# Last group norm by tile, three tanh additions and one mix addition on GpSimd

## The chip, the cores and the metric

The kernel runs on one core of a Trainium2 chip. The metric is the device time of one execution in microseconds, median of three runs. All numbers of single instructions come from one profiled execution.

## The reference, cut to what matters

The input x is 16 images of 16x16 positions with 128 channels, f32. Two blocks are added to it, each behind a group norm `_gn` (32 groups of 4 channels, moments over an image):

```python
x = x + _L0_conv_ref(_gn(x), ...)        # image norm, q/k/v, attention over the 16 rows of an image, wo, residual
x = x + jnp.tanh(jnp.einsum('btsd,do->btso', _gn(x), W) + b)
```

The change concerns the second line for the second half of the images: its norm (channel moments, group means, squared deviations of the channel means, group variance, root, factor and shift), its dense product, tanh and the sum.

## The kernel before

The program is written by hand for each engine, in a fixed order, with semaphores between engines. The 16 images are worked in two halves of 8 (h = 0, 1). Half h is a matrix of 128 channels by 2048 columns (16 positions w, by 8 images, by 16 rows), worked as 4 tiles of 512 columns (k = 0 to 3, 4 positions w each). "Part" 0 is tiles 0 and 1, part 1 is tiles 2 and 3; an image's share of a part is 128 columns in 8 runs of 16.

The last stretch, which the change touches, goes like this before:

- `mixed(1)` on TensorE (L503) makes four mix tiles in PSUM. VectorE adds each to `base` and writes `x1T[1]` (`add_attention`, L683); after two tiles it takes the statistics of the eight images for that part (`image_stats`, L609), then the channel moments (`channel_moments`, L615).
- TensorE makes group means (`group_means`, L454), VectorE the deviations and their square (`squared_deviations`, L621 to L623), TensorE the group variance (`group_variance`, L459), VectorE adds the terms (`variances`, L628), ScalarE takes the root (`roots`, L355), VectorE the reciprocal and shift (`factors`, L644, L646).
- `normalise(1, x1T, x1hat, 1)` is split by image: VectorE images 0 to 3 (L650), ScalarE 4 and 5 (L361), GpSimd 6 and 7 (L298), part 0 first, then part 1. TensorE waits for a whole part (`wait_normalised`).
- Meanwhile the first half's dense product (L513) gets its tanh on ScalarE (L329), VectorE adds x1T to it (`add_tanh`, L691, four times), TensorE transposes the sum into the output's layout (`output_natural`, L420, tiles named "o"), ScalarE (tiles 0, 1; L331) and VectorE (tiles 2, 3; `output_copy`, L695) copy it out of PSUM, and SP stores it.
- ScalarE loads the root's table (L400) behind the first half's tanh, copies output tile 0, takes the root, loads the tanh table (L403), and then starts its pieces of the last norm.
- The second half's result: x1 is transposed (`x1_natural`, L420), a bias product (`dense_bias`, L521) opens a bank, four dense products of a tile close it (`dense`, L527), ScalarE applies tanh, VectorE adds (`result`, L701), SP stores.

PSUM has six banks in a ring and two of their own. `take_bank` makes TensorE wait until the previous contents of a bank have been read. The bank of second-half tile 2 (`y`, 1, 2) held output tile 2 before, and that of tile 3 held output tile 3; both are emptied by VectorE's `output_copy`. Bank 0 of the ring serves mix tile 2 and then the first transposed x1 tile.

VectorE's order at the end: moments, tanh addition 0, squares, addition 1, variances, addition 2, factors, part 0 of the norm, addition 3, part 1, output copies and results. GpSimd does nothing between the first half's norm (to about 44.6 us) and its share of the last one.

Of the kernel before, what the change touches and what calls it, by code (L numbers as in the profile page):

```python
# [22 lines left out]
ALU = mybir.AluOpType  # L23
# [8 lines left out]
TW = 4  # L32
# [9 lines left out]
KP = K // PARTS  # L42

O_ACT = range(0, 2)
SHARES = [[(range(0, 4), range(4, 6), range(6, BH)), (range(0, 5), range(5, BH), ())],
          [(range(0, 2), range(2, 5), range(5, BH)), (range(0, 4), range(4, 6), range(6, BH))]]
RING = 6
# [22 lines left out]
def build(nc, x, vectors, weights, bias, out):  # L70
# [4 lines left out]
    with ExitStack() as ctx:  # L75
# [3 lines left out]
        def sem(name):  # L79
            return ctx.enter_context(nc.semaphore(name))  # L80
# [82 lines left out]
        base_factors_done, base_done, xsum_done = sem("base_factors_done"), sem("base_done"), sem("xsum_done")  # L163

        mask_done = sem("mask_done")
        sum_done, o_dve_read = sem("sum_done"), sem("o_dve_read")
        s_psum, max_done, exp_done = sem("s_psum"), sem("max_done"), sem("exp_done")
        probs_done, pT_psum, pT_done = sem("probs_done"), sem("pT_psum"), sem("pT_done")

        def tile(t, k):  # L170
            return t[:, k * TN:(k + 1) * TN]
# [4 lines left out]
        def of_image(t, b):  # L176

            return t[:, :].rearrange("c (w b h) -> c w b h", w=W, b=BH)[:, :, b, :]

        def of_part(t, b, part):  # L180

            return of_image(t, b)[:, part * WP:(part + 1) * WP, :]

        def factor(n, h):

# [11 lines left out]
        def bank_read(stage, h, k):  # L197

            if stage == "o":
                return (read["o"], k + 1) if k in O_ACT else (o_dve_read, k + 1 - len(O_ACT))  # L200
            return read[stage], (k + 1 if stage == "x1" else tile_no(h, k))

        def pieces(h, k):
# [4 lines left out]
        def tile_no(h, k):  # L208
            return K * h + k + 1
# [20 lines left out]
        def _(pool):  # L230
# [8 lines left out]
            def constants():  # L239

                pool.memset(idle[:, :], 0.0).then_inc(idle_done, 1)  # L241
                step(pool.memset(ident[:, :], 0.0))
                pool.affine_select(out=ident[:, :], in_=ident[:, :], compare_op=ALU.not_equal, fill=1.0, base=0,
                                   pattern=[[-1, C]], channel_multiplier=1).then_inc(consts, 1)
                pool.memset(ones[:, :], 1.0)
                pool.memset(ones3[:, :], 1.0)
                pool.memset(minus_half[:, :], -0.5)
                pool.memset(mask[:, :], 0.0)
                step(pool.memset(mean_of_group[:, :], 1.0 / GROUP))
                for t, size, fill in ((mean_of_group, GROUP, 0.0), (mask, H, OFF_BLOCK)):  # L250
                    view = t[:, :].rearrange("p (g j) -> p g j", j=size)
                    step(pool.affine_select(out=view, in_=view, compare_op=ALU.is_ge, fill=fill, base=0,
                                            pattern=[[-size, C // size], [0, size]], channel_multiplier=1))
                    last = pool.affine_select(out=view, in_=view, compare_op=ALU.is_ge, fill=fill, base=size - 1,
                                              pattern=[[size, C // size], [0, size]], channel_multiplier=-1)
                last.then_inc(consts, 1)
# [37 lines left out]
            def normalise(n, src, to, h):  # L294
                pool.wait_ge(shift_done[n][h], 1)
                for part in range(PARTS):
                    for b in SHARES[n][h][2]:
                        last = pool.tensor_scalar(of_part(to[h], b, part), of_part(src[h], b, part), factor(n, h)[:, b:b + 1],  # L298
                                                  shift[n][h][:, b:b + 1], ALU.mult, ALU.add)
                    last.then_inc(norm_pool[n][h], 1)  # L300

            constants()
            scaled_weights()
            wide_vector()
# [2 lines left out]
                sum_over_w(h)  # L307
                residual(h)
            inverse_root(0)
            for h in range(HALVES):  # L310
                normalise(1, x1T, x1hat, h)

        @block.scalar
        def _(act):
# [37 lines left out]
            def roots(n, h):  # L352
                act.wait_ge(var_done[n][h], 1)
                cols = slice(0, 2 * BH if n == 0 else BH)
                act.activation(rstd[n][h][:, cols], var[n][h][:, cols], ACT.Sqrt).then_inc(rstd_done[n][h], 1)  # L355

            def normalise(n, src, to, h, parts=range(PARTS)):
                act.wait_ge(shift_done[n][h], 1)
                for part in parts:
# [2 lines left out]
                                              bias=shift[n][h][:, b:b + 1], scale=factor(n, h)[:, b:b + 1])  # L362
                    last.then_inc(norm_act[n][h], 1)

            def exponentials(h):
                act.wait_ge(max_done, h + 1)
                act.activation(probs[h][:, :], scores[h][:, :], ACT.Exp, bias=row[h][:, 1:2], scale=SCALE,
                               accum_out=row[h][:, 2:3]).then_inc(exp_done, 1)
# [27 lines left out]
            probs_out(1)  # L396
            evacuate("v", v_nat, 1, range(3, K))
            normalise(1, x1T, x1hat, 0)
            evacuate("y", th, 0)
            act.preload_act_table(ACT.Sqrt)  # L400
            evacuate("o", y_nat, 0, O_ACT[:1])
            roots(1, 1)
            act.preload_act_table(ACT.Tanh)  # L403
            normalise(1, x1T, x1hat, 1)
            evacuate("o", y_nat, 0, O_ACT[1:])
            evacuate("y", th, 1)

# [1 line left out]
        def _(pe):  # L409
# [51 lines left out]
            def wait_normalised(n, h, k):  # L461
# [3 lines left out]
                if SHARES[n][h][2]:  # L465
                    pe.wait_ge(norm_pool[n][h], part)

            def queries(h):
                for k in range(K):
                    wait_normalised(0, h, k)  # L470
                    o = take_bank("q", h, k)
                    pe.matmul(o[:, :], AM[:, 0:C], tile(xhat[h], k), start=True, stop=True).then_inc(made["q"], 1)  # L472
# [31 lines left out]
                    last.then_inc(made["mix"], 1)  # L504

            def x1_natural(h, k):
                pe.wait_ge(read["mix"], tile_no(h, k))
                transposes("x1", x1T, h, k)

            def dense_transposed(h, k):  # L510
# [2 lines left out]
                pe.matmul(o[:, :], w_sb[:, W1], tile(x1hat[h], k), start=True, stop=True).then_inc(made["y"], 1)  # L513

            def output_natural(h, k):
                pe.wait_ge(sum_done, k + 1)
                transposes("o", th, h, k)

            def dense_bias(h, k):
# [2 lines left out]

            def dense(h, k):
                o = bank("y", h, k)
                wait_normalised(1, h, k)
                for i in range(TW):
                    last = pe.matmul(col(o, i), col(x1hat[h], TW * k + i), w_sb[:, W1], start=False, stop=(i == TW - 1))  # L527
                last.then_inc(made["y"], 1)
# [46 lines left out]
            for k in range(K):  # L575
                dense_transposed(0, k)
            x1_natural(1, 0)
            x1_natural(1, 1)
            group_means(1, 1)
            x1_natural(1, 2)  # L580
            output_natural(0, 0)
            group_variance(1, 1)
            output_natural(0, 1)
            x1_natural(1, 3)
            dense_bias(1, 0)
            output_natural(0, 2)
            pe.wait_ge(var_done[1][1], 1)
            dense_bias(1, 1)
            dense(1, 0)
            dense(1, 1)  # L590
            output_natural(0, 3)
            dense_bias(1, 2)
            dense(1, 2)
# [4 lines left out]
        def _(dve):  # L598
# [55 lines left out]
            def normalise(n, src, to, h, parts=range(PARTS)):  # L654
                dve.wait_ge(shift_done[n][h], 1)
                for part in parts:
                    normalise_images(n, src, to, h, part, SHARES[n][h][0]).then_inc(norm_dve[n][h], 1)

            def base_factors(h):

                a, r = base_affine[h], rstd[0][h]
                dve.scalar_tensor_tensor(a[:, 0, :], r[:, 0:BH], 1.0, ones[:, 0:BH], ALU.add, ALU.mult)
                step(dve.scalar_tensor_tensor(a[:, 1, :], group_mv[0][h][:, :, 0], -1.0, r[:, 0:BH], ALU.mult, ALU.mult))
                dve.wait_ge(AM_done, 1)
                dve.scalar_tensor_tensor(a[:, 1, :], a[:, 1, :], cv[:, 0:1], ones[:, 0:BH], ALU.add, ALU.mult).then_inc(base_factors_done, 1)
# [12 lines left out]
            def add_attention(h):  # L678

                dve.wait_ge(base_done, h + 1)  # L680
                for k in range(K):
                    dve.wait_ge(made["mix"], tile_no(h, k))
                    last = dve.tensor_tensor(tile(x1T[h], k), bank("mix", h, k)[:, :], tile(base[h], k), ALU.add)  # L683
                    last.then_inc(read["mix"], 1)
                    if k % KP == KP - 1:
                        dve.wait_ge(read["mix"], tile_no(h, k))
                        image_stats(1, x1T, h, k // KP)

            def add_tanh(h, k):
                dve.wait_ge(read["y"], tile_no(h, k))  # L690
                dve.tensor_tensor(tile(th[h], k), tile(x1T[h], k), tile(th[h], k), ALU.add).then_inc(sum_done, 1)  # L691

            def output_copy(h, k):
                dve.wait_ge(made["o"], k + 1)
# [65 lines left out]
            normalise(1, x1T, x1hat, 0)  # L760
            add_attention(1)
            channel_moments(1, 1)
            add_tanh(0, 0)
            squared_deviations(1, 1)
            add_tanh(0, 1)
            variances(1, 1)
            add_tanh(0, 2)
            factors(1, 1)
            normalise(1, x1T, x1hat, 1, range(0, 1))
            add_tanh(0, 3)  # L770
            normalise(1, x1T, x1hat, 1, range(1, PARTS))
            output_copy(0, 2)
            result(1, 0)
            output_copy(0, 3)
# [24 lines left out]
```

## Time and profile before

| | before |
|---|---|
| median of 3 runs | 66.48 us (66.46 to 66.65) |
| the profiled execution | 66.75 us |
| its span, first to last instruction | 65.0 us |
| TensorE matmul / weight load | 57.2 / 44.7 us busy |
| VectorE | 47.9 us busy |
| ScalarE | 36.9 us busy |
| GpSimd | 31.5 us busy |
| chain that ended last | TensorE 50%, VectorE 27%, ScalarE 10%, DMA 5% |
| granted TensorE clock | 0.997 of 2.4 GHz |

In the rows of the trace, PE is TensorE, PEld its weight load, DVE is VectorE, ACT is ScalarE, POOL is GpSimd, SP the engine that issues the DMAs; L is a line of the kernel. Consecutive instructions of one kind are merged into one row with their count. The instructions of an engine overlap by some tens of nanoseconds, so a series is a little shorter than its pieces. The shares of busy time are means over stages with different limits; what a step is worth is read from the stage it stands in.

### The profile page before, as it was taken

Reading aid. Unit: us, or ns where it says so; the run is one execution under the profiler, and the core shown is the slowest. Engines: PE = TensorE matmul, PEld = TensorE weight load, DVE = VectorE, ACT = ScalarE, POOL = GpSimd, SP = SyncE. Lnnn points to the kernel's source line nnn. Section 1 sums busy time; section 2 is a strip of 40 time slices with the busy share of each in tenths; the row PEclk is TensorE's granted clock in tenths of the full one; section 3 lists DMA queues with packets and bytes.
Section 4 is the critical chain, followed back from the end, with each engine's and each line's share of the span. In section 5 each row is a group of like instructions: output and inputs, shape, how many; then the busy total and the mean of one; then the engine's idle time right before and its main releaser. Section 6 shows DMA issues by size and latency. Waiting matters only on the chain.

```text
span 65.0 us, 1202 instructions
## 1 busy us (share of the span) xinstructions
PE 57.2 (88%) x375; PEld 44.7 (69%) x376; DVE 47.9 (74%) x200; ACT 36.9 (57%) x77; POOL 31.5 (48%) x57
## 2 busy tenths in 40 slices
PE   1999958699999999999999999999999999799600
PEld 0339646495548799899845999999943785687500
DVE  0038999689799679977999434645999999987440
ACT  0703737419988089976057300979548879982500
POOL 5870030109899899202998999794000006800000
PEclk9999999999999999999999999999999999999998
DMA  0589991000000000000000000000000004039962
GB/s 0 140 299 296 303 381 76 0 0 5 0 10 0 0 0 0 0 0 5 0 0 10 5 0 0 0 0 0 0 0 0 5 0 161 5 150 329 328 244 84
DMA packets 2749, 4.61 MB, mean 71 GB/s; under 512 B 435, under 2 KB 694, under 8 KB 2742
## 3 DMA queue, kind: packets, MB, share of 16 engines
q1 hardware_dynamic: 2592, 4.52, 20.4%
q8 instruction: 3, 0.05, 0.4%
q14 instruction: 4, 0.03, 0.1%
q10 hardware_dynamic: 150, 0.01, 0.1%
HBM read 2.43 MB, written 2.10 MB: 70 GB/s over the span
## 4 chain that ended last, share of the span: by engine, by line
PE 50%; DVE 27%; ACT 10%; DMA 5%; issue 2%; ACTq 1%; DVEq 1%
DVE stats L609 12%; PE ring L490 11%; PE own L479 9%; PE ring L503 8%; PE ring L472 5%; DMA b<-bias_dram 5%; PE ring L527 3%; DVE mv L615 3%; PE own L527 3%; DVE x1T L683 3%; ACT xhat L361 2%; PE ring L420 2%; ACT L403 2%; ACT xT L331 1%; PE own L454 1%
## 5 line engine op out<-in xcount | busy, mean ns | idle before, releaser
L298 POOL TENSOR_SCALAR x1hat<-x1T,rstd,shift 128x128 f32<-128x128 f32 x10 | 5.1, 527 | 9.9 <-DVE shift L646 9.9
L286 POOL TENSOR_SCALAR base<-xT,base_affine 128x256 f32<-128x256 f32 x16 | 8.6, 562 | 0.2
L479 PEld LDWEIGHTS own<-xhat,qT 128*128 128x128 f32 x64 | 7.8, 192 | 1.0 <-issue 1.0
L479 PE MATMUL own<-xhat,qT 128*128 128x128 f32 x64 | 8.4, 280 | 0.0
L490 PE MATMUL ring<-AM,xhat 128*128 128x128 f32 x64 | 7.9, 278 | 0.0
L503 PE MATMUL ring<-probsT,v_nat 128*128 128x128 f32 x64 | 7.6, 277 | 0.0
L490 PEld LDWEIGHTS ring<-AM,xhat 128*128 128x128 f32 x64 | 7.5, 193 | 0.0
L323 ACT ACTIVATE qT<-ring,u_kq 128x512 f32<-128x512 f32 x8 | 5.4, 692 | 3.5 <-PE ring L472 3.5
L472 PE MATMUL ring<-xhat,AM 128*128 128x512 f32 x16 | 7.3, 597 | 0.1
L503 PEld LDWEIGHTS ring<-probsT,v_nat 128*128 128x128 f32 x64 | 7.3, 192 | 0.0
L534 PE MATMUL ring<-idle 128*128 128x512 bf16 x16 | 6.1, 510 | 1.4 <-POOL idle L241 1.4
L683 DVE TENSOR_TENSOR x1T<-ring,base 128x512 f32<-128x512 f32 x8 | 5.3, 689 | 2.5 <-PE ring L503 2.2
L609 DVE BATCH_NORM_STATS2 stats<-xT 128x6 f32<-128x128 f32 x32 | 6.7, 274 | 0.4 <-ACT xT L331 0.4
L275 POOL TENSOR_TENSOR base<-xhat 128x1024 f32<-128x1024 f32 x2 | 4.7, 2360 | 4.3 <-ACT xhat L361 4.3
L609 DVE BATCH_NORM_STATS2 stats<-x1T 128x6 f32<-128x128 f32 x32 | 6.6, 279 | 0.1
L331 ACT COPY xT<-ring 128x512 f32<-128x512 f32 x8 | 4.5, 597 | 3.3 <-PE ring L420 3.0
L650 DVE TENSOR_SCALAR xhat<-xT,rstd,shift 128x128 f32<-128x128 f32 x18 | 5.8, 387 | 0.1
L420 PE MATMUL ring<-ident,x_nat 128*128 128x128 f32 x32 | 5.3, 313 | 0.1
L420 PEld LDWEIGHTS ring<-ident,x_nat 128*128 128x128 f32 x32 | 4.6, 169 | 1.0 <-issue 0.4
L472 PEld LDWEIGHTS ring<-xhat,AM 128*128 128x128 f32 x16 | 2.9, 190 | 3.4 <-issue 3.2
L331 ACT COPY v_nat<-ring 128x512 f32<-128x512 f32 x8 | 4.5, 581 | 1.2 <-PE ring L490 1.0
L534 PEld LDWEIGHTS ring<-idle 128*128 128x128 bf16 x17 | 2.1, 131 | 3.3 <-issue 1.7
(113 smaller groups left out, 100.9 us busy)
## 6 DMA issues: line engine op xcount, KB each, us to landing
x_nat<-x_dram SPq DMA_DIRECT2D x8, 256.0 KB, 5.6
out_dram<-y_nat SPq DMA_DIRECT2D x7, 256.0 KB, 2.8
w_sb<-weights_dram SPq DMA_DIRECT2D x1, 320.0 KB, 5.6
out_dram<-y_nat SPq DMA_DIRECT2D x2, 128.0 KB, 2.1
vec<-vectors_dram ACTq DMA_DIRECT2D x1, 3.5 KB, 3.8
b<-bias_dram ACTq DMA_DIRECT2D x1, 1.5 KB
```

Of the source, the lines that this page charges most:

```text
L286: last = pool.tensor_scalar(of_image(base[h], b), of_image(xT[h], b), base_affine[h][:, 0, b:b + 1], base_affine[h][:, 1, b:b + 1], ALU.mu ...
L323: ins = act.activation(tile(to[h], k), bank(stage, h, k)[:, :], ACT.Identity, bias=u_kq[:, 0:1])
L331: ins = act.copy(tile(to[h], k), bank(stage, h, k)[:, :])
L420: last = pe.transpose(col(out_t, i), col(src[h], TW * k + i), ident[:, :])
L472: pe.matmul(o[:, :], AM[:, 0:C], tile(xhat[h], k), start=True, stop=True).then_inc(made["q"], 1)
L479: pe.matmul(o, col(qT[h], w), col(xhat[h], w), start=(w == 0), stop=(w == W - 1))
L490: last = pe.matmul(col(o, i), col(xhat[h], TW * k + i), AM[:, C:2 * C], start=True, stop=True)
L503: last = pe.matmul(col(o, i), col(v_nat[h], TW * k + i), probsT[h][:, :], start=True, stop=True)
L534: pe.matmul(o[:, :], idle[:, 0:P], idle[:, :], start=True, stop=True)
L609: last = dve.bn_stats(stats[n][h][:, b, part, :], of_part(src[h], b, part))
L650: last = dve.tensor_scalar(of_part(to[h], b, part), of_part(src[h], b, part), factor(n, h)[:, b:b + 1], shift[n][h][:, b:b + 1], ALU.mult, ...
L683: last = dve.tensor_tensor(tile(x1T[h], k), bank("mix", h, k)[:, :], tile(base[h], k), ALU.add)
```

## The change

- VectorE no longer adds mix tile 2 of the second half. ScalarE copies that tile from PSUM to x1T (after its share of the first half's last norm), GpSimd adds `base` to it in place, and VectorE waits for GpSimd (`pool_added`) before the statistics of part 1.
- GpSimd makes tanh additions 0 to 2 of the first half; VectorE keeps addition 3, now behind the variances.
- The last norm goes in three steps: tile 0 (VectorE 5 images, GpSimd 3, ScalarE none), tile 1, and part 1 (VectorE 4, ScalarE 2, GpSimd 2 in each). An image's share of a tile is 64 columns. TensorE waits by step.
- TensorE's order: group means ahead of the second x1 transposition, group variance ahead of the third; output tile 0 behind them; output tile 2 behind the products of tiles 0 and 1, next to output tile 3. ScalarE takes the root ahead of output tile 0's copy.

```diff
+SUM_POOL = range(0, 3)
+K_POOL = 2
+LAST_SHARES = [(range(0, 5), (), range(5, BH)), (range(0, 4), range(4, 6), range(6, BH)), (range(0, 4), range(4, 6), range(6, BH))]
...
+        def of_step(t, b, i):
+            first, last = ((0, TW), (TW, WP), (WP, W))[i]
+            return of_image(t, b)[:, first:last, :]
...
+            if stage == "mix" and h == 1:
+                return (mix_copied, 1) if k == K_POOL else (read["mix"], K + k + 1 - (k > K_POOL))
...
+            def add_tanh(h, k):
+                pool.wait_ge(read["y"], tile_no(h, k))
+                pool.tensor_tensor(tile(th[h], k), tile(x1T[h], k), tile(th[h], k), ALU.add).then_inc(sum_pool, 1)
...
-            for h in range(HALVES):
-                normalise(1, x1T, x1hat, h)
+            normalise(1, x1T, x1hat, 0)
+            pool.wait_ge(mix_copied, 1)
+            pool.tensor_tensor(tile(x1T[1], K_POOL), tile(x1T[1], K_POOL), tile(base[1], K_POOL), ALU.add).then_inc(pool_added, 1)
+            for k in SUM_POOL:
+                add_tanh(0, k)
+            last_normalise(x1T, x1hat)
...
             normalise(1, x1T, x1hat, 0)
+            act.wait_ge(made["mix"], tile_no(1, K_POOL))
+            act.copy(tile(x1T[1], K_POOL), bank("mix", 1, K_POOL)[:, :]).then_inc(mix_copied, 1)
             evacuate("y", th, 0)
             act.preload_act_table(ACT.Sqrt)
+            roots(1, 1)
             evacuate("o", y_nat, 0, O_ACT[:1])
-            roots(1, 1)
             act.preload_act_table(ACT.Tanh)
-            normalise(1, x1T, x1hat, 1)
+            last_normalise(x1T, x1hat)
...
+            def wait_last_normalised(k):
+                i = min(k, KP)
+                pe.wait_ge(norm_dve[1][1], i + 1)
+                if i:
+                    pe.wait_ge(norm_act[1][1], i)
+                pe.wait_ge(norm_pool[1][1], i + 1)
...
             x1_natural(1, 0)
+            group_means(1, 1)
             x1_natural(1, 1)
-            group_means(1, 1)
+            group_variance(1, 1)
             x1_natural(1, 2)
             output_natural(0, 0)
-            group_variance(1, 1)
+            dense_bias(1, 0)
+            pe.wait_ge(var_done[1][1], 1)
+            dense_bias(1, 1)
             output_natural(0, 1)
             x1_natural(1, 3)
-            dense_bias(1, 0)
-            output_natural(0, 2)
-            pe.wait_ge(var_done[1][1], 1)
-            dense_bias(1, 1)
             dense(1, 0)
             dense(1, 1)
+            output_natural(0, 2)
             output_natural(0, 3)
...
             add_attention(1)
             channel_moments(1, 1)
-            add_tanh(0, 0)
             squared_deviations(1, 1)
-            add_tanh(0, 1)
             variances(1, 1)
-            add_tanh(0, 2)
+            add_tanh(0, 3)
             factors(1, 1)
-            normalise(1, x1T, x1hat, 1, range(0, 1))
-            add_tanh(0, 3)
-            normalise(1, x1T, x1hat, 1, range(1, PARTS))
+            last_normalise(x1T, x1hat)
```

In `add_attention(1)` VectorE skips tile 2 and waits for `pool_added` behind tile 3. `last_normalise` on VectorE, GpSimd and ScalarE runs through `LAST_SHARES`, step by step, image by image, and counts a semaphore up once a step.

## Rows read from the trace of the kernel before

**Rows 1.** The chain of waits, 50 to 65 us: start, length, engine, tile, line.

```profile
50.79 0.72 DVE mv L615 x8
...
51.56 0.39 PE own L454 x2
51.95 0.93 PE ring L420 x8
...
52.91 0.59 ACT y_nat L331
...
53.62 1.28 ACT L403
...
54.92 0.89 ACT x1hat L361 x2
...
55.90 2.02 PE own L527 x16
57.92 0.44 PE ring L420 x4
...
60.08 1.10 PE ring L527 x8
```

**Rows 2.** Timeline of VectorE, 41 to 65 us: start, length, then the instruction.

```profile
47.79 1.29 DVE L683 TENSOR_TENSOR x1T<-ring,base 128x512 f32<-128x512 f32 x2
...
51.99 0.16 DVE L621 TENSOR_TENSOR spread<-mv,own 128x8 f32<-128x8 f32 x1
...
52.27 0.17 DVE L623 TENSOR_TENSOR spread<-spread 128x8 f32<-128x8 f32 x1
...
54.15 1.17 DVE L650 TENSOR_SCALAR x1hat<-x1T,rstd,shift 128x128 f32<-128x128 f32 x4
...
58.39 0.69 DVE L695 COPY y_nat<-ring 128x512 f32<-128x512 f32 x1
```

**Rows 3.** Timeline of VectorE, 28.4 to 34.2 us.

```profile
28.72 0.23 DVE L665 SCALAR_TENSOR_TENSOR base_affine<-base_affine,cv,ones 128x8 f32<-128x8 f32 x1
...
32.75 1.29 DVE L683 TENSOR_TENSOR x1T<-ring,base 128x512 f32<-128x512 f32 x2
```

**Rows 4.** Timeline of ScalarE, 41 to 65 us.

```profile
43.98 2.42 ACT L361 ACTIVATE x1hat<-x1T,shift,rstd 128x128 f32<-128x128 f32 x6
48.03 0.69 ACT L329 ACTIVATE th<-ring,vec 128x512 f32<-128x512 f32 x1 [1.64 <-PE ring L513]
...
51.31 1.28 ACT L400 ACT_TABLE_LOAD   x1
```

**Rows 5.** Timeline of GpSimd, 28.4 to 34.2 us.

```profile
32.89 1.27 POOL L278 TENSOR_TENSOR base<-base 128x512 f32<-128x512 f32 x1
```

**Rows 6.** Timeline of TensorE, 41 to 65 us.

```profile
50.41 1.04 PE L420 MATMUL ring<-ident,x1T 128*128 128x128 f32 x8
...
58.29 0.38 PE L521 MATMUL ring<-b_rows,ones 3*128 3x512 bf16 x1
```

**Rows 7.** Timeline of GpSimd, 19.3 to 22.1 us.

```profile
19.42 2.08 POOL L278 TENSOR_TENSOR base<-base 128x512 f32<-128x512 f32 x2
21.58 0.46 POOL L279 TENSOR_TENSOR xsum<-base 128x128 f32<-128x128 f32 x1
```

**Rows 8.** Timeline of VectorE, 19.3 to 22.1 us.

```profile
20.83 0.70 DVE L665 SCALAR_TENSOR_TENSOR base_affine<-base_affine,cv,ones 128x8 f32<-128x8 f32 x1
...
21.71 0.34 DVE L623 TENSOR_TENSOR spread<-spread 128x8 f32<-128x8 f32 x1
```

**Rows 9.** Timeline of VectorE, 37.5 to 38 us.

```profile
37.77 0.18 DVE L623 TENSOR_TENSOR spread<-spread 128x8 f32<-128x8 f32 x1
```

**Rows 10.** Timeline of GpSimd, 37.5 to 38 us.

```profile
37.21 1.10 POOL L286 TENSOR_SCALAR base<-xT,base_affine 128x256 f32<-128x256 f32 x2
```

**Rows 11.** Timeline of GpSimd, 41 to 65 us.

```profile
54.21 2.43 POOL L298 TENSOR_SCALAR x1hat<-x1T,rstd,shift 128x128 f32<-128x128 f32 x4 [9.62 <-DVE shift L646]
```

**Rows 12.** Windows, 11.0 to 11.9 us: length, busy and count by engine, PEclk, DMA, GB/s.

```profile
11.00:11.90 0.90, 0.08 (x2) 0.06 (x1) 0.72 (x8) 0.90 (x4) 0.37 (x1) 1.00 0.00 0
```

More of the change, by code:

```diff
@@ L165, in build @@
         mask_done = sem("mask_done")
-        sum_done, o_dve_read = sem("sum_done"), sem("o_dve_read")
+        sum_dve, sum_pool, o_dve_read = sem("sum_dve"), sem("sum_pool"), sem("o_dve_read")
+        mix_copied, pool_added = sem("mix_copied"), sem("pool_added")
         s_psum, max_done, exp_done = sem("s_psum"), sem("max_done"), sem("exp_done")
@@ L300, in normalise, with last_normalise @@
                     last.then_inc(norm_pool[n][h], 1)
+            def last_normalise(src, to):
+                pool.wait_ge(shift_done[1][1], 1)
+                for i, shares in enumerate(LAST_SHARES):
+                    for b in shares[2]:
+                        last = pool.tensor_scalar(of_step(to[1], b, i), of_step(src[1], b, i), factor(1, 1)[:, b:b + 1],
+                                                  shift[1][1][:, b:b + 1], ALU.mult, ALU.add)
+                    last.then_inc(norm_pool[1][1], 1)
+            def add_tanh(h, k):
+                pool.wait_ge(read["y"], tile_no(h, k))
+                pool.tensor_tensor(tile(th[h], k), tile(x1T[h], k), tile(th[h], k), ALU.add).then_inc(sum_pool, 1)
             constants()
@@ L363, in normalise, with last_normalise @@
                     last.then_inc(norm_act[n][h], 1)
+            def last_normalise(src, to):
+                act.wait_ge(shift_done[1][1], 1)
+                for i, shares in enumerate(LAST_SHARES):
+                    if shares[1]:
+                        for b in shares[1]:
+                            last = act.activation(of_step(to[1], b, i), of_step(src[1], b, i), ACT.Identity,
+                                                  bias=shift[1][1][:, b:b + 1], scale=factor(1, 1)[:, b:b + 1])
+                        last.then_inc(norm_act[1][1], 1)
             def exponentials(h):
@@ L506, in x1_natural @@
             def x1_natural(h, k):
-                pe.wait_ge(read["mix"], tile_no(h, k))
+                if k == K_POOL:
+                    pe.wait_ge(pool_added, 1)
+                else:
+                    pe.wait_ge(*bank_read("mix", h, k))
                 transposes("x1", x1T, h, k)
@@ L515, in output_natural @@
             def output_natural(h, k):
-                pe.wait_ge(sum_done, k + 1)
+                if k in SUM_POOL:
+                    pe.wait_ge(sum_pool, k + 1)
+                else:
+                    pe.wait_ge(sum_dve, 1)
                 transposes("o", th, h, k)
@@ L524, in dense @@
                 o = bank("y", h, k)
-                wait_normalised(1, h, k)
+                wait_last_normalised(k)
                 for i in range(TW):
@@ L657, in normalise, with last_normalise @@
                     normalise_images(n, src, to, h, part, SHARES[n][h][0]).then_inc(norm_dve[n][h], 1)
+            def last_normalise(src, to):
+                dve.wait_ge(shift_done[1][1], 1)
+                for i, shares in enumerate(LAST_SHARES):
+                    for b in shares[0]:
+                        last = dve.tensor_scalar(of_step(to[1], b, i), of_step(src[1], b, i), factor(1, 1)[:, b:b + 1],
+                                                 shift[1][1][:, b:b + 1], ALU.mult, ALU.add)
+                    last.then_inc(norm_dve[1][1], 1)
             def base_factors(h):
@@ L681, in add_attention @@
                 for k in range(K):
+                    if (h, k) == (1, K_POOL):
+                        continue
                     dve.wait_ge(made["mix"], tile_no(h, k))
@@ L685, in add_attention @@
                     if k % KP == KP - 1:
-                        dve.wait_ge(read["mix"], tile_no(h, k))
+                        dve.wait_ge(*bank_read("mix", h, k))
+                        if h == 1 and k > K_POOL:
+                            dve.wait_ge(pool_added, 1)
                         image_stats(1, x1T, h, k // KP)
@@ L690, in add_tanh @@
                 dve.wait_ge(read["y"], tile_no(h, k))
-                dve.tensor_tensor(tile(th[h], k), tile(x1T[h], k), tile(th[h], k), ALU.add).then_inc(sum_done, 1)
+                dve.tensor_tensor(tile(th[h], k), tile(x1T[h], k), tile(th[h], k), ALU.add).then_inc(sum_dve, 1)
             def output_copy(h, k):
```

## The prediction, made before the change was run

> **What bounds the kernel now.** I read the chain of waits first, from its end backwards, and only then the timelines of the engines that stand in it. After 50.8 us the chain passes through one unit of work after another, and every one is late because the one ahead of it was [rows 1]: channel moments on VectorE until 51.51, the group means on TensorE at 51.56, eight transposes behind them until 52.88, ScalarE's copy of output tile 0 at 52.91, the table load for tanh at 53.62 to 54.90, two pieces of the last norm on ScalarE until 55.81, and from 55.90 a TensorE that hardly stops. Two things are to be seen there. First, the last norm is gated by ScalarE: VectorE begins its own pieces at 54.15 [rows 2], ScalarE only at 54.92, and the two tile products that need them run from 55.90 to 57.92. Second, what comes after 57.92 is a fixed line: four transposes (0.44), then the bias and the product of the last two tiles. Whatever enters that line or delays its head is paid in full.
>
> **The change, step by step.**
>
> *Moments.* VectorE loses one addition of a mix tile to x1T. Two of them take 1.29 [rows 2, 3] and one VectorE pass over a tile of that size in PSUM 0.69 [rows 2], so 0.60 goes: the moments end at 50.91. The cover for what ScalarE and GpSimd do in its place: ScalarE ends six norm pieces at 46.40 and then idles to 48.03 [rows 4], so the copy of 0.59 [rows 1] fits from about 46.3 to 46.9; GpSimd's addition of 128x512 is priced by the nearest row at 1.27 [rows 5], ending at about 48.3 with a tenth for the hand-over; VectorE needs it after its own next addition, at 47.79 + 0.69 = 48.48. Spare 0.2. A VectorE addition with one operand in PSUM stood beside such a GpSimd addition (two in 1.29, as elsewhere) [rows 2, 3, 5], so these don't disturb each other.
>
> *Group means.* They move ahead of one set of transposes. Eight transposes took 1.04 from 50.41 [rows 6], so four are issued by about 50.9, and the product starts at 50.91 + 0.05 = 50.96, done 0.39 later at 51.35 [rows 1]. VectorE's difference follows 0.04 later at 51.39, and the square of it 0.28 after that (51.99 to 52.27) [rows 2], at **51.67**. So far 0.60 is won.
>
> *Where the square lands.* GpSimd's three tanh additions start when the first tanh tile exists, 48.03 + 0.69 = 48.72 [rows 4], plus 0.1: three times 1.27 gives 48.82 to 50.09, 51.36 and 52.63. The square, an instruction with two operands in SBUF, falls into the third. The trace shows what that does: beside GpSimd's two additions, which end at 21.50 [rows 7], a tiny VectorE operation with two SBUF operands took 0.70 and ended at 21.53 [rows 8], where it takes 0.23 when GpSimd is idle [rows 3]; and the square itself, begun at 21.71 beside an addition that ends at 22.04 [rows 7], took 0.34 and ended at 22.05 [rows 8], against 0.17 [rows 2]. I therefore put its end at 52.65, where before it ended at 52.44. The 0.60 that was won is gone, and 0.21 with it. Behind the square wait the variances, the fourth tanh addition and the factors on VectorE, and TensorE, which has the variance product next in its order.
>
> The Trainium skill has this as a rule (SBUF — State Buffer, section "Who interferes with whom"): a VectorE instruction with two SBUF inputs and a GpSimd instruction that reads SBUF exclude each other, and the one that begins second waits until the first has finished. The two waits above agree with it, 0.70 and 0.34 long; by the rule the sum stays as it is, and without it the square would be done at 51.84, which is the second rival below.
>
> One row speaks against certainty: a square begun at 37.77, just as GpSimd went from one one-operand piece to the next (two in 1.10 from 37.21), took 0.18 [rows 9, 10]. Beginning close to the seam, it got in.
>
> *Variance product and output tile 0.* Before, TensorE did tile 0 of the first output ahead of the variance product, and ScalarE copied it at 52.91, while VectorE was still at the variances [rows 1, 2]. Now the order is variance product, four transposes of x1, four of output tile 0. The variance product starts at 52.65 + 0.05 = 52.70, and what follows it is as long as what followed the group means: 51.56 to 52.88 is 1.32 for a small product and eight transposes [rows 1]. So tile 0 is made at 54.02 and copied from 54.05 to 54.64, **1.14 later than before**. The root now runs ahead of that copy, which gains nothing, because the copy stands between it and the table load.
>
> *Last norm.* The table load (1.28) ends at 55.94, ScalarE starts at 55.96. Two pieces of 64 columns replace two of 128, which took 0.89 [rows 1]. Half of that, 0.45, is the lower bound. But 512 columns of a copy take 0.59 [rows 1], so 64 columns less can hardly save more than 0.07 a piece: I take 0.78, until 56.74. VectorE starts at about 54.3 (54.15 and at most the 0.21 of the square) with five pieces, four of 128 having taken 1.17 [rows 2]; GpSimd has three, four of 128 having taken 2.43 [rows 11]. With GpSimd's pieces between 0.30 and 0.61, taken as 0.45, the first tile product starts at about 55.75 and ends at about 56.75. The second waits for ScalarE: 56.74 + 0.10 (55.81 to 55.90) [rows 1], and with 1.10 for eight products [rows 1] ends at 57.94. Before: 57.92. The early start of the first tile buys nothing.
>
> *The line to the end.* Output tile 2 was transposed before the tile products; now it comes after them, beside tile 3. Its bank is the one that the next bias product writes, and VectorE must empty it first: 0.44 for the transposes, 0.04, 0.69 for VectorE's copy [rows 1, 2], 0.05 back. The bias product starts 1.22 after the tile products, where before it started at 58.29, 0.37 after them [rows 6]: **0.85 more**. Tile 3's transposes lie within that wait; the second bias finds its bank empty (two more VectorE operations of about 0.6 end 2.4 after the tile products, TensorE arrives at 2.7). What is behind (ScalarE's tanh, the results, SP's stores, each store still after its own result) shifts whole.
>
> **Sum.** -0.60 (addition) + 0.81 (square) + 0.93 (tile 0 and so the table load, at 1.14 instead of 0.21) - 1.12 (one-tile wait and shorter pieces in place of the whole part: tile products end 0.02 late instead of 1.14) + 0.85 = **+0.87**. The profiled execution took 66.75 for a span of 65.0, so 67.62; it stood 0.27 above the median of 66.48, which becomes **67.35**.
>
> Bounds: GpSimd additions at 1.27 to 1.35 apart move the square's end from 52.6 to 52.9; ScalarE's pieces 0.45 to 0.89; GpSimd's pieces at 0.61 would hold the first tile product until 56.2 and the second to 57.2. Together -0.3 to +0.35 around the sum: 67.05 to 67.7.
>
> **Rivals.**
>
> *The square gets in at the seam.* If the third tanh addition begins after 51.67, the square is done at 51.84, tile 0 is copied at 53.24, ScalarE's pieces are done at 55.93. Then VectorE's fourth tanh addition, also with two SBUF operands, waits for the third one of GpSimd until about 52.96, ends at 53.56, and the last norm starts 0.53 later (as from the root's end at 53.62 to 54.15) [rows 1, 2], at 54.1. With GpSimd's three pieces at 0.30 to 0.45 the first tile product starts at 55.15 to 55.6 and the second ends 2.02 later [rows 1], 0.75 to 0.30 ahead of 57.92. With the 0.85 of the end: +0.10 to +0.55, 66.6 to 67.0. It takes a delay of 0.31 over two additions. For it: the row at 37.77; against it: the rows of such additions have steady lengths.
>
> *No exclusion at all* (the long rows between 20 and 22 us had another cause): the square ends at 51.84, the root starts behind the table load that ends at 52.59 [rows 4], takes about 0.2, the norm starts 0.53 later at 53.3, and ScalarE alone gates the second tile product: at 56.03, ending at 57.13; +0.85 - 0.79 = +0.06. With ScalarE pieces at half price it ends 0.38 earlier, at 66.16: **faster**. The point that decides is whether the square ends before 52.0. Against it stand two rows that end within 0.03 of GpSimd's.
>
> *TensorE loses its clock* while it waits for the square, idle from about 51.7 to 52.70. The products and transposes up to tile 0 would take twice as long, +1.0 or more: 68.4. Against it: in a stretch of 0.90 in which it worked 0.08, the granted clock stayed at 1.00, 2.4 GHz [rows 12].
>
> **Chances.** Forecast 0.68; square at the seam 0.13; no exclusion 0.09; clock 0.04; something that I don't see 0.06. The range from 66.4 to 67.75 leaves out the faster end of the no-exclusion case, the clock and half of the unseen. A measurement of this kernel can tell about 0.3% (0.2 us) from no change. Faster by more than that: part of the no-exclusion case and of the unseen, 0.08. Within: a little of the seam case and the rest of the no-exclusion case, 0.12. Slower: 0.80.
>
> **What the profile after would show.** The moments end at 50.9; the square (L623's successor) takes about 1 us and ends with GpSimd's third tanh addition; TensorE is idle for about 1 us from 51.7; ScalarE copies output tile 0 at about 54.05 and its norm starts at about 55.95; the first tile product at 55.75, the second's end at 57.9; the bias product of the third tile waits for VectorE's copy of output tile 2. I am wrong if the square takes 0.17, if tile 0 is copied before 53.5, or if that bias product finds its bank empty.

## The result and the profile after

| | before | after |
|---|---|---|
| median of 4 runs | 66.56 us (66.46 to 67.67) | 67.95 us (67.45 to 68.41) |
| ratio after to before | | 1.021, 95% interval 1.012 to 1.030 |
| ratio, second measurement (experiment e6) | | 1.009, 95% interval 1.004 to 1.015 |
| profiled execution | 66.75 | 68.41 |
| its span | 65.0 | 66.7 |
| first mix addition of the second half (start) | 44.56 | 44.57 |
| last product's end | 61.16 | 61.95 |
| last result's end | 62.45 | 63.23 |
| SP's wait for the last store | 1.7 | 2.5 |

The change makes the kernel slower. Forecast were 67.35 and a range up to 67.75; the measured median lies above the range. The ratios leave out executions more than 1.5% longer than the fastest of their kernel; the medians hold all of them. The table shows where the two profiled executions part: to the last result they differ by 0.78 us (forecast 0.87), and behind it by another 0.9, for which the forecast had nothing. The profiled execution is the slowest of the four after the change; the others have no trace.

Timeline of VectorE after the change (start, length, instruction), which answers to [rows 2]:

```profile
47.80 0.69 DVE L745 TENSOR_TENSOR x1T<-ring,base 128x512 f32<-128x512 f32 x1
48.53 1.64 DVE L661 BATCH_NORM_STATS2 stats<-x1T 128x6 f32<-128x128 f32 x8
50.20 0.71 DVE L667 BATCH_NORM_AGGREGATE mv<-stats 128x2 f32<-128x12 f32 x8
...
51.69 0.86 DVE L675 TENSOR_TENSOR spread<-spread 128x8 f32<-128x8 f32 x1
53.03 0.17 DVE L680 SCALAR_TENSOR_TENSOR var<-own,group_mv 128x8 f32<-128x8 f32 x1 [0.48 <-PE own L498]
53.11 0.68 DVE L755 TENSOR_TENSOR th<-x1T,th 128x512 f32<-128x512 f32 x1
...
54.14 3.16 DVE L715 TENSOR_SCALAR x1hat<-x1T,rstd,shift 128x64 f32<-128x64 f32 x13
58.33 0.69 DVE L759 COPY y_nat<-ring 128x512 f32<-128x512 f32 x1 [1.02 <-PE ring L459]
```

The moments end at 50.91, 0.60 earlier than before, and the square (L675, an operation of 8 columns) takes 0.86 instead of 0.17. GpSimd's timeline shows what it stands beside; its three additions end at 52.53, the square at 52.55:

```profile
46.96 1.27 POOL L336 TENSOR_TENSOR x1T<-x1T,base 128x512 f32<-128x512 f32 x1 [2.36 <-ACT x1T L437]
48.81 3.72 POOL L324 TENSOR_TENSOR th<-x1T,th 128x512 f32<-128x512 f32 x3 [0.59 <-ACT th L357]
54.21 3.24 POOL L318 TENSOR_SCALAR x1hat<-x1T,rstd,shift 128x64 f32<-128x64 f32 x7 [1.69 <-DVE shift L698]
```

ScalarE's timeline, which answers to [rows 1, 4]: the root stands at 53.23, the copy of output tile 0 at 53.95 (52.91 before), the tanh table at 54.56 (53.62 before), the norm at 55.85 (54.92 before):

```profile
51.32 1.28 ACT L439 ACT_TABLE_LOAD   x1
53.23 0.21 ACT L383 ACTIVATE rstd<-var 128x8 f32<-128x8 f32 x1 [0.62 <-DVE var L680]
53.95 0.58 ACT L359 COPY y_nat<-ring 128x512 f32<-128x512 f32 x1 [0.52 <-PE ring L459]
54.56 1.28 ACT L442 ACT_TABLE_LOAD   x1
55.85 1.54 ACT L398 ACTIVATE x1hat<-x1T,shift,rstd 128x64 f32<-128x64 f32 x4
```

TensorE's timeline, which answers to [rows 1, 6]: it waits 0.75 for the square, runs the products of tiles 0 and 1 from 55.61 to 57.85 (55.90 to 57.92 before), and the bias product of tile 2 waits until 59.07 (58.29 before) for VectorE's copy:

```profile
52.60 0.39 PE L498 MATMUL own<-spread,mean_of_group 128*128 128x8 f32 x2 [0.75 <-DVE spread L675]
...
55.61 2.24 PE L579 MATMUL own<-w_sb,x1hat 128*128 128x128 f32 x16
57.69 1.04 PE L459 MATMUL ring<-ident,th 128*128 128x128 f32 x8
59.07 0.38 PE L573 MATMUL ring<-b_rows,ones 3*128 3x512 bf16 x1 [0.35 <-DVE y_nat L759]
...
60.79 1.16 PE L579 MATMUL ring<-w_sb,x1hat 128*128 128x128 f32 x8
```

Windows behind the last result after the change (length, busy time and count by engine, granted clock, DMA share, GB/s): the stores run at 200 to 370 GB/s until 64.9, and then for another microsecond at 20 to 25, a sixteenth of the 373 of the first window, with a DMA share of 0.06 to 0.07: one of the 16 DMA engines is late, and the end waits for it.

```profile
62.90:63.40 0.50, 0.00 (x0) 0.00 (x0) 0.33 (x1) 0.00 (x0) 0.00 (x0) 1.00 1.04 373
...
64.40:64.90 0.50, 0.00 (x0) 0.00 (x0) 0.00 (x0) 0.00 (x0) 0.00 (x0) 1.00 0.63 211
64.90:65.40 0.50, 0.00 (x0) 0.00 (x0) 0.00 (x0) 0.00 (x0) 0.00 (x0) 0.98 0.07 25
65.40:65.90 0.50, 0.00 (x0) 0.00 (x0) 0.00 (x0) 0.00 (x0) 0.00 (x0) 0.50 0.06 20
```

### The profile page after: what moved, and what is told of

Read it like the earlier page. It is cut to its first block, busy times and chain, and to the rows that moved or that the text cites. A ratio compares the mean times of both kernels' runs of the same rounds, so it can differ in the third digit from the quotient of the medians.

```text
span 66.7 us, 1212 instructions
## 1 busy us (share of the span) xinstructions
PE 57.8 (87%) x375; PEld 45.1 (68%) x376; DVE 46.8 (70%) x201; ACT 37.1 (56%) x78; POOL 37.4 (56%) x64
## 4 chain that ended last, share of the span: by engine, by line
PE 61%; DVE 20%; ACT 5%; DMA 5%; issue 2%; ACTq 1%; DVEq 1%
PE ring L549 11%; PE ring L536 11%; PE own L525 8%; DVE stats L661 7%; PE ring L562 5%; PE ring L518 5%; DMA b<-bias_dram 5%; PE ring L459 4%; PE own L579 3%; PE ring L579 3%; ACT xhat L389 2%; DVE mv L667 2%; PE own L498 2%; DVE spread L675 2%; ACT xT L359 1%
## 5 line engine op out<-in xcount | busy, mean ns | idle before, releaser
L745 DVE TENSOR_TENSOR x1T<-ring,base 128x512 f32<-128x512 f32 x7 | 4.7, 690 | 2.8 <-PE ring L549 2.5
L702 DVE TENSOR_SCALAR xhat<-xT,rstd,shift 128x128 f32<-128x128 f32 x18 | 5.3, 358 | 0.1
L318 POOL TENSOR_SCALAR x1hat<-x1T,rstd,shift 128x64 f32<-128x64 f32 (+1 forms) x7 | 3.2, 477 | 1.7 <-DVE shift L698 1.7
```

Source lines behind the costliest of these rows:

```text
L702: last = dve.tensor_scalar(of_part(to[h], b, part), of_part(src[h], b, part), factor(n, h)[:, b:b + 1], shift[n][h][:, b:b + 1], ALU.mult, ...
```

## The experiments

Executions reach the first mix addition of the second half at 44.3 to 47.7 us, the kernel before alone at 44.6 to 47.7, so the traces are compared from the start of that addition: the columns "last product" and "last result" are counted from it. Up to the last result this measure repeats within 0.02 us. The last column measures the tail, what comes behind the last result.

| kernel | square took | last product | last result | SP's wait for the last store |
|---|---|---|---|---|
| before | 0.17 | 16.60 | 17.88 | 1.7 |
| e5, e11: before again | 0.17, 0.17 | 16.60, 16.60 | 17.88, 17.88 | 1.7, 2.1 |
| e4: before without two stores | 0.17 | 16.61 | 17.88 | 1.8 |
| after | 0.86 | 17.38 | 18.66 | 2.5 |
| e6, e10: after again | 0.88, 0.86 | 17.40, 17.38 | 18.68, 18.66 | 1.8, 2.5 |
| e1: third addition after the square | 0.17 | 17.19 | 18.47 | 1.8 |
| e2: output tile 2 early | 0.86 | 16.86 | 18.14 | 2.6 |
| e3: after without two stores | 0.86 | 17.38 | 18.66 | 2.0 |
| e8: output tile 0 early | 0.86 | 17.17 | 18.44 | 1.7 |
| e7: three repairs | 0.17 | 16.09 | 17.37 | 1.7 |
| e9: three repairs, copy first | 0.17 | 15.82 | 17.10 | 2.7 |

Theories for the compute part: *exclusion* (VectorE's operation with two SBUF operands waits out GpSimd's addition) against another cause for the long square. For the tail, the long wait for the last store: the *store queue* (the late store of output tile 2 bunches the stores, so that they queue) against *chance* (the late DMA engine comes and goes with the execution).

**e1: the square without its neighbour.**

```diff
             def add_tanh(h, k):
                 pool.wait_ge(read["y"], tile_no(h, k))
+                if k == 2:
+                    pool.wait_ge(spread_done[1][1], 1)
```

> The changed kernel, but GpSimd's third tanh addition waits until VectorE's square is done. Exclusion theory (a VectorE operation with two SBUF operands and a GpSimd addition can't run together): the square takes 0.17 us instead of 0.86 and ends at 51.86 us instead of 52.55; the variance product starts at 51.9, output tile 0 is copied at 53.3 instead of 53.95, ScalarE's last norm starts at 55.2 instead of 55.85. But VectorE's fourth tanh addition, issued at 52.4, now meets the third one of GpSimd (about 51.95 to 53.2) and ends near 53.9, so the last norm on VectorE starts at 54.2 as now, the first tile product at 55.6 as now, and the second ends only 0.15 earlier: about 0.15 us off the time. Rival (the square was long for another reason): it still takes 0.86.

The square took 0.17, and the fourth tanh addition, now beside the third, 1.40 instead of 0.68. VectorE and then GpSimd, e1 (start, length, instruction):

```profile
53.11 0.17 DVE L677 TENSOR_TENSOR spread<-spread 128x8 f32<-128x8 f32 x1
53.76 0.17 DVE L682 SCALAR_TENSOR_TENSOR var<-own,group_mv 128x8 f32<-128x8 f32 x1 [0.48 <-PE own L500]
53.84 1.40 DVE L757 TENSOR_TENSOR th<-x1T,th 128x512 f32<-128x512 f32 x1
```
```profile
53.42 1.27 POOL L326 TENSOR_TENSOR th<-x1T,th 128x512 f32<-128x512 f32 x1 [0.69 <-DVE spread L677]
```

GpSimd's addition ends at 54.69, VectorE's 0.55 later at 55.24. Exclusion holds, and the wait moved to the next operation with two SBUF operands: the last product comes 0.19 earlier (expected 0.15), not 0.69. What VectorE did there with one SBUF operand was not held up: in the changed kernel its statistics took 1.64 beside GpSimd's additions (48.53), as long as in the kernel before, where GpSimd idled.

**e2: output tile 2 ahead of the last products.**

```diff
             x1_natural(1, 3)
+            output_natural(0, 2)
             dense(1, 0)
             dense(1, 1)
-            output_natural(0, 2)
             output_natural(0, 3)
```

> The changed kernel with output tile 2 transposed ahead of the products of tiles 0 and 1 again, as in the kernel before. Both theories: VectorE's copy of it is done by 57.9, the third tile's bias product starts right behind output tile 3, at about 58.45 instead of 59.07, and the last result is 0.6 us earlier. Store-queue theory (the late store of output tile 2 bunches six stores, so the last one lands later behind its issue): the last store also lands about 2.1 us behind its issue instead of 2.6 to 3.4, together -1.1 us, about 66.8. Straggler theory (the long landings are chance): -0.6 us, about 67.3, with the same spread as the changed kernel.

The last product comes 0.52 earlier (expected 0.6): the bias product no longer waits, but output tile 3 now waits for ScalarE's copy of tile 1, whose bank it takes. TensorE, e2:

```profile
55.96 2.11 PE L579 MATMUL own<-w_sb,x1hat 128*128 128x128 f32 x16
58.22 0.63 PE L459 MATMUL ring<-ident,th 128*128 128x128 f32 x4 [0.15 <-ACT y_nat L359]
58.78 0.39 PE L573 MATMUL ring<-b_rows,ones 3*128 3x512 bf16 x1
```

The store of tile 2 left early, and still SP waited 2.6 for the last store. The time, 1.019 times the kernel before (1.003 to 1.035), is too wide an interval to see 0.5 us.

**e3 and e4: without the stores of output tiles 2 and 3**, e3 from the changed kernel, e4 from the one before:

```diff
-            for h, k in ((0, 0), (0, 1), (0, 2), (1, 0), (0, 3), (1, 1), (1, 2), (1, 3)):
+            for h, k in ((0, 0), (0, 1), (1, 0), (1, 1), (1, 2), (1, 3)):
```

> The changed kernel without the stores of output tiles 2 and 3 of the first half (that half of the first eight images' output is not written). The compute stays as it is: the last product at 61.95, the last store issued at 63.3. Store-queue theory: the queue is empty ahead of the last stores, which land 2.0 us behind their issue; span 65.4 to 65.6, about 67.2 us, runs within 0.2 of each other. Straggler theory: 67.5 to 68.4 as with all stores.

> The kernel before without the stores of output tiles 2 and 3 of the first half (not written). Store-queue theory: its queue already had a pause between 61.5 and 62 us, so the last store lands as before, 66.3 to 66.5 us. If landings are longer in any kernel by chance alone, it shows the same spread as the kernel before.

e3 took 67.39 to 68.19 us, 1.017 times before (1.003 to 1.031), where the store-queue theory expected about 67.2 within 0.2; e4 measured 1.000 (0.995 to 1.005). With a quarter of the stores gone the time stayed, as far as these intervals show, so the number of stores alone doesn't explain the 0.9. In its one profile e3 waited 2.0 for its last store, not 2.5.

**e5, e6, e10, e11: both kernels again, unchanged.**

> The kernel before once more, for the profile of a second execution. From the first mix addition of the second half (44.56 us in the first profile) to the last product's end 16.60, to the last result 17.88, as in the first profile and within 0.03. Chance theory of the tail: the stretch from the last store's issue to its last packet (1.46 in the first profile, 1.72 with two stores fewer) differs by some tenths, with the moment at which the 16 KB instruction packet of queue q8 comes (54.6 us in the first, 63.05 in the other). Queue theory: it stays at 1.5 whatever that packet does.

> The changed kernel once more, with five rounds. The stretch from the first mix addition to the last product's end is 17.38 and to the last result 18.66 again. Chance theory: the last packets come 1.5 us behind the last issue if the 16 KB instruction packet comes before 60 us, and 2.5 if it comes among the stores; mean time about 0.8 to 1.4 above the kernel before. Queue theory: 2.5 in every execution, and 1.4 or more in the mean. My forecast of +0.87 holds for the compute part in both.

> The changed kernel, a third profile for the tail. Chance theory: 18.66 to 18.68 from the first mix addition to the last result; from the last issue to the last packet 1.5 if the 16 KB packet of queue q8 comes before 60 us, 2.0 to 2.6 if it comes between 61 and 62.5. Against it: 2.0 or more with an early packet, or 1.5 with one between 61 and 62.5.

> The kernel before, a third profile for the tail, on the same chip. Chance theory: 17.88 to the last result; 1.5 from the last issue to the last packet with an early 16 KB packet, about 1 us more if it comes between 60 and 62. If the packet were a matter of the changed program, it would come near 54.6 here a third time.

The compute part repeats to 0.02. The tail doesn't, in either kernel. SP's wait for the last store in the changed kernel (first profile, e6, e10) and in the kernel before (e11):

```profile
SPq L79 <- DMA out_dram<-y_nat: 2.5, 1, 2.5
```
```profile
SPq L79 <- DMA out_dram<-y_nat: 1.8, 1, 1.8
```
```profile
SPq L79 <- DMA out_dram<-y_nat: 2.5, 1, 2.5
```
```profile
SPq L75 <- DMA out_dram<-y_nat: 2.1, 1, 2.1
```

So e6, with the same bunched stores as the first profile, has no late engine: bunching alone does not make the long wait. What goes with the late engine is a single 16 KB packet of q8, a queue that the profile marks "instruction". In the changed kernel's first profile it came at 61.87 us and took 0.95, among the stores; in e10 at 61.62; in e6 at 54.13, ahead of them. DMA view, window 61.5 to 63 us of the changed kernel and 53.5 to 55.5 us of e6 (packets, MB, share of 16 engines):

```profile
q1 hardware_dynamic: 253, 0.47, 96.1%
q8 instruction: 1, 0.02, 4.0%
```
```profile
q1 hardware_dynamic: 64, 0.13, 17.2%
q8 instruction: 1, 0.02, 3.7%
```

In the kernel before it came at 54.58 and 54.59 (waits 1.7, 1.7) and once, in e11, at 60.09 among the stores (2.1; 0.4 more, where about 1 was expected). So the packet isn't a matter of the changed program alone. In the other profiles it came at 61.48 in e2 and 61.20 in e3 (waits 2.6 and 2.0), at 63.05 in e4 (1.8), and at 59.03, 58.07 and 54.42 in e1, e8 and e7 (1.8, 1.7, 1.7).

With all stores and the packet within 2.3 us ahead of the last store's issue the wait was 2.5 to 2.6 (after, e10, e2); with two stores fewer and the packet as late it was 2.0 and 1.8 (e3, e4). So how full the queue is may still set what a late packet costs, and the kernel before was not seen with all its stores and a packet as late.

The packet isn't the whole story either: in e11 and in e9 one DMA issue of SP also took 1.2 us instead of 0.33, and e9 waited 2.7 with a packet at 57.54, four microseconds ahead of its last store. In e9 it was not one engine that was late: all 16 were still busy between 63.0 and 63.5 (share 0.95), with the last store issued at 61.55. Both long issues, and one of 0.84 in e10, began while the packet was under way (in e9 at 58.10, the packet from 57.54 to 58.95); yet in the changed kernel's first profile and in e2 an issue at such a moment took 0.33. The stores of e9, then of e11, by line (shortest, median and longest issue in ns, first and last start):

```profile
L237 SPq DMA_DIRECT2D out_dram<-y_nat x9: 332/431/1226, 53.2 to 61.5; - x9
```
```profile
L225 SPq DMA_DIRECT2D out_dram<-y_nat x9: 332/432/1194, 56.6 to 65.6; - x9
```

What sets the moment of the packet, and what holds up an issue, stays open.

e6 has more executions than the first measurement and puts the change at 1.009 (1.004 to 1.015); the medians of all executions there are 68.00 and, for the kernel before, 67.83.

**e8: output tile 0 early**, from the changed kernel:

```diff
             x1_natural(1, 1)
+            output_natural(0, 0)
             group_variance(1, 1)
             x1_natural(1, 2)
-            output_natural(0, 0)
...
-            roots(1, 1)
             evacuate("o", y_nat, 0, O_ACT[:1])
+            roots(1, 1)
```

> The changed kernel with output tile 0 transposed ahead of the variance product and copied ahead of the root again, as before; the square still waits for GpSimd. Table-load theory (the copy of tile 0 holds back the tanh table): table load at 8.9 behind the first mix addition instead of 9.98, ScalarE's pieces done at 55.5. Since the first tile product is still gated by GpSimd's pieces (55.6), the second then follows it without a gap: last product 0.15 earlier, 17.23 instead of 17.38. If ScalarE alone had gated the second tile product, 0.8 would come back.

The table load came 8.89 behind the first mix addition, ScalarE's norm 1.09 earlier than in the changed kernel, counted the same way, and the last product only 0.21 earlier (17.17; expected 17.23). TensorE, e8, waits for GpSimd's pieces instead:

```profile
55.82 2.02 PE L579 MATMUL own<-w_sb,x1hat 128*128 128x128 f32 x16 [0.58 <-POOL x1hat L318]
```

**e7 and e9: repairs together**, from the changed kernel: e1's wait, e2's order, output tile 0 ahead of the group variance (the root stays ahead of its copy), and on VectorE

```diff
-            add_tanh(0, 3)
             factors(1, 1)
             last_normalise(x1T, x1hat)
-            output_copy(0, 2)
...
             def last_normalise(src, to):
                 for i, shares in enumerate(LAST_SHARES):
+                    if i == 2:
+                        add_tanh(0, 3)
+                        output_copy(0, 2)
```

In e9 the two added lines stand in the other order.

> The changed kernel with three repairs: GpSimd's third tanh addition waits for the square; output tile 0 is transposed ahead of the group variance, output tile 2 ahead of the last products; VectorE's fourth tanh addition and its copy of output tile 2 stand between its second and third step of the last norm. Exclusion theory: square 0.17 us, ScalarE's norm at 54.8 instead of 55.85, first tile product at 54.9 instead of 55.6, second ending at 57.0 instead of 57.85, third tile's bias product at 57.4 instead of 59.07; last product end 15.8 behind the first mix addition instead of 17.38 (before: 16.60). Time: 0.7 us below the kernel before if the stores keep up, 0.2 below if eight stores in six us become the bound. Rival (the last norm's pieces on GpSimd and VectorE are the bound whatever stands ahead): last product at 16.6 or later.

> As the kernel with three repairs, with one exchange on VectorE: between its second and third step of the last norm first the copy of output tile 2 (one operand, in PSUM), then the fourth tanh addition (two operands in SBUF). Exclusion theory: there the addition, 55.34 to 56.02, held up GpSimd's piece at 55.06, which took 1.06 instead of 0.46 and with it the second tile's product by 0.36. Now that piece takes 0.46, the second tile's product follows the first without a gap and ends 12.3 behind the first mix addition instead of 12.85; the addition instead meets a GpSimd piece of the third step, which has time. The third tile's product then waits for VectorE's third step (end 13.2), so the last product ends 15.75 to 15.8 instead of 16.09 (before: 16.60). Time: 0.8 us below the kernel before, 65.6 to 65.8, if the stores keep up. Rival (GpSimd's piece was long for another reason): 16.09 again.

e7's last product came at 16.09 (expected 15.8), because TensorE waited 0.36 between the two tiles; GpSimd's fifth piece, beside VectorE's addition from 55.34 to 56.02, took 1.06. The row of that wait names ScalarE, but ScalarE's pieces of the tile had ended at 55.40, GpSimd's ended at 56.12. In e9 the same piece took 0.47 and the wait was gone: 15.82 (expected 15.75 to 15.8). TensorE and GpSimd in e7, then GpSimd in e9, then TensorE in e9:

```profile
56.27 1.13 PE L581 MATMUL own<-w_sb,x1hat 128*128 128x128 f32 x8 [0.36 <-ACT x1hat L400]
```
```profile
55.06 1.06 POOL L318 TENSOR_SCALAR x1hat<-x1T,rstd,shift 128x64 f32<-128x64 f32 x1
```
```profile
54.88 0.47 POOL L318 TENSOR_SCALAR x1hat<-x1T,rstd,shift 128x64 f32<-128x64 f32 x1
```
```profile
54.60 2.02 PE L581 MATMUL own<-w_sb,x1hat 128*128 128x128 f32 x16
56.59 0.63 PE L461 MATMUL ring<-ident,th 128*128 128x128 f32 x4
57.16 0.38 PE L575 MATMUL ring<-b_rows,ones 3*128 3x512 bf16 x1
57.52 1.16 PE L581 MATMUL ring<-w_sb,x1hat 128*128 128x128 f32 x8
```

Times: e7 0.988 (0.976 to 1.001), from two of its six executions; e9 **0.985 (0.977 to 0.994)**, from three of its twelve, faster than the kernel before. The medians of all executions are 67.50 for e9 and 67.88 for the kernel before beside it. e9's trace gains 0.78 on the kernel before to the last result, 1.2% of 66.5, but its wait of 2.7 took that back in this execution: span 65.1 against 65.0. The changed kernel itself ran only once beside e9 (e10, 68.93); in the traces e9's last result comes 1.56 earlier than that of the changed kernel.

## Why the prediction was wrong, and where it was right

- *Moments and square.* Moments forecast to end at 50.91, measured 50.91; square at 51.67 to 52.65, measured 51.69 to 52.55. GpSimd's additions followed each other every 1.22, not 1.27, which is the 0.1. The 0.70 and 0.34 that the prediction calls waits are whole operations; by its own rows 0.47 and 0.17 of them were wait. Shown by e1, e7 and e9: without GpSimd beside it the square takes 0.17. The rivals that let it through are out: it met the third addition in all six profiles that kept that order (after, e2, e3, e6, e8, e10), 0.86 to 0.88 each time.
- *Output tile 0 and the table load.* Copy forecast from 54.05, measured 53.95; ScalarE's norm at 55.96, measured 55.85; two pieces of 64 columns 0.78, measured 0.77 (55.85 to 56.62). But the 0.93 that the sum put down to the late table load is not what it costs: e8 took the delay away and got back 0.21, since GpSimd's pieces gate the first tile product at almost the same time. The sum held because I had costed that gate too (55.75; measured 55.61). In the case without exclusion, pieces at half of 0.89 would save 0.33, not the 0.38 of the prediction.
- *Tile products and the bank.* Second tile forecast to end at 57.94, measured 57.85; bias product 1.22 behind it in both. e2 gave back 0.52 of the 0.85: what the early order of tile 2 saves, the next bank's wait partly takes.
- *TensorE's clock* did not fall while it waited 0.75: the granted clock was 1.00 (2.4 GHz) from 51.85 to 62.00, and that rival is out.
- **The step that failed** is the last one of the line to the end, that "what is behind (ScalarE's tanh, the results, SP's stores, each store still after its own result) shifts whole". Up to the last result it did: +0.78 against a forecast of +0.87. The last store did not: SP waited 2.5 for it instead of 1.7. The runs showed in its place a tail that changes from execution to execution of one program (1.7 to 2.1 before, 1.8 to 2.5 after), together with a 16 KB packet late among the stores in most of the long ones, and not with the bunching of stores alone. My range of -0.3 to +0.35 was made of compute steps alone and had no room for it. With the short wait of 1.8 the changed kernel took 67.39 (e6), inside the range.

The median of 67.95 itself belongs to an execution without a trace. Whether its excess lies in the tail, or ahead of the changed stretch, where executions also differ, is not shown; what sets the tail stays open.

The forecast of +0.87, a ratio of 1.013, lies inside both measured intervals (1.012 to 1.030 and 1.004 to 1.015). It was a forecast of the compute part, which gave 0.78; that the whole ratio fits as well is in part luck, since the tail varies by as much. The base of 66.48 rests on three executions; a fourth of the same kernel took 67.67. Whether the changed kernel draws the long tail more often than the one before is not settled by three profiles of each.

## What to carry to other kernels

In these traces work moved to GpSimd was not off VectorE's path where VectorE reads two operands from SBUF: look where each short VectorE operation with two SBUF operands falls, and let GpSimd wait for it with a semaphore, or put a VectorE operation that reads PSUM there. Look also at what the delayed operation meets next: e1 got back 0.19 of 0.69. When one of several gates is cleared, price the one right behind it before counting the gain; two gates of the second tile's product stood 0.2 us apart here. And give the range of a forecast a term for the last store's landing, taken from more than one profile.

## What the runs showed of the hardware that I had not expected

Exclusion works the other way as well: GpSimd's norm piece of 64 columns took 1.06 instead of 0.47 when VectorE's 128x512 addition began 0.28 after it (e7), and ended 0.10 after it. In e9 a piece of the last step that began together with the addition took 1.10 instead of 0.53 and ended 0.42 after it:

```profile
55.76 1.10 POOL L318 TENSOR_SCALAR x1hat<-x1T,rstd,shift 128x128 f32<-128x128 f32 x1
```

VectorE's addition kept its 0.68 both times. Without those 0.68, 0.38 and 0.42 of the two pieces remain, a little less than their usual lengths, so the piece in e7 seems to have stood still with part of its work done. The start in the trace doesn't tell which of the two waits. The Trainium skill (SBUF — State Buffer, section "Who interferes with whom") says that whichever issues first has the ports for its whole instruction. The square in the changed kernel agrees, ending 0.02 after the GpSimd addition that began 0.43 before it; the piece in e7 does not, if its start in the trace is taken for the moment at which it claims the ports.

One late DMA engine of 16 went with an end of the kernel 0.7 us later (2.5 against 1.8 of wait in two executions of one program): at a DMA share of 0.06 the last store still moved 20 GB/s until 65.9, and SP's wait ended only behind it. And a single DMA issue of SP took 1.2 us, against the usual 0.33 to 0.53, in two of the thirteen profiled executions, one of the kernel before and one of the repaired kernel, and 0.84 in a third (e10).
